# A decoder layer on one core: another order of work in the tile pipeline of cross-attention

## What was changed

The steps stay as they are, with the same waits in each; their order in the list of each engine changes.
- VectorE: masking ahead of the scaling of the routed tile; the subtraction of the maximum directly behind the maximum, ahead of the scaling of rows; the logits' copy ahead of the division of the heads.
- ScalarE: the first guess of 1/sd directly behind the first half of the probabilities; the router's copy ahead of the queries; the exponential ahead of the second guess.
- TensorE: the router's turn behind the second half of the probabilities' turns, and its product behind the query product; both were last in the pass. The scores stay second in the pass, ahead of the heads' product.

```diff
@@ ScalarE
                 if at(PROBS):
                     probs_out(i - PROBS, 0)
+                if at(0):
+                    guesses(0, i)
                 if at(QUERY):
                     rows_out(i - QUERY)
                 if at(PROBS):
                     probs_out(i - PROBS, 1)
+                if at(ROUTE):
+                    routed_out(i - ROUTE)
                 if at(QUERY):
                     queries(i - QUERY)
-                if at(0):
-                    guesses(0, i)
                 if at(PROBS):
                     heads_out(i - PROBS)
                 if at(MIX):
                     mixed_out(i - MIX)
-                if at(ROUTE):
-                    routed_out(i - ROUTE)
+                if at(SCORE):
+                    exponential(i - SCORE)
                 if at(MIX):
                     guesses(1, i - MIX)
-                if at(SCORE):
-                    exponential(i - SCORE)
@@ VectorE
                 if at(0):
                     heads_in(i)
+                if at(SCORE):
+                    masked(i - SCORE)
                 if at(ROUTE):
                     kept(i - ROUTE)
-                if at(SCORE):
-                    masked(i - SCORE)
                 if at(0):
                     attended(i)
                 if at(SCORE):
                     maximum(i - SCORE)
+                    below_maximum(i - SCORE)
                 if at(0):
                     rows(i)
-                if at(SCORE):
-                    below_maximum(i - SCORE)
+                if at(ROUTE):
+                    logits(i - ROUTE)
                 if at(PROBS):
                     heads_divided(i - PROBS)
                 if at(MIX):
                     mixed(i - MIX)
-                if at(ROUTE):
-                    logits(i - ROUTE)
@@ TensorE
                 if at(PROBS):
                     probs_turn(i - PROBS, 1)
+                if at(ROUTE):
+                    router_turn(i - ROUTE)
                 if at(QUERY):
                     query_product(i - QUERY)
+                if at(ROUTE):
+                    router_product(i - ROUTE)
                 if at(PROBS):
                     cross_values(i - PROBS)
@@
                 if at(MIX):
                     mixed_product(i - MIX)
-                if at(ROUTE):
-                    router_turn(i - ROUTE)
-                    router_product(i - ROUTE)
```

## The program it belongs to

```python
x = _layernorm(x + attn(x))                 # x: 2 x 1024 x 256; the last product of attn is "@ wo"
# cross-attention, 16 heads of 16 columns, 77 context rows
q = split_heads(x @ Wq + bq); k = split_heads(ctx @ Wk + bk); v = split_heads(ctx @ Wv + bv)
logits = einsum('bhqd,bhkd->bhqk', q, k) / 4 - mask * FMAX
o = einsum('bhqk,bhkd->bhqd', softmax(logits), v)
x = _layernorm(x + merge(o) @ Wo + bo)
# experts: top 2 of 8 by x @ router_w.T, silu(x @ gate.T) * (x @ up.T) @ down.T, each expert's
# output times the mean weight of its tokens; sum over experts
x = _layernorm(x + ffn(x))
```

## Baseline

| | before |
|---|---|
| median of 3 runs | 1197.68 us (1195.85 to 1198.91) |
| profiled execution | 1198.7 us, span 1196.8 us |
| TensorE matmul / VectorE / ScalarE busy over the span | 81% / 60% / 55% |
| granted TensorE clock, mean | 0.896 |
| 586 to 612 us (two passes of the pipeline, about): TensorE / VectorE / ScalarE / GpSimd busy | 20.41 / 14.81 / 12.08 / 7.59 us of 26 |
| masking steps of the 16 tiles | from 485.0 to 678.4 us |

### Its profile

One profiled execution on the slowest core, in us unless ns is written; L12 is line 12 of the kernel. 1 busy time (PEld: TensorE's weight loads), 2 busy tenths in 40 slices (PEclk: granted clock), 3 DMA queues, 4 the chain that ended last, 5 costly groups with the idle time before them and its releaser, 6 DMA issues.

```text
span 1196.8 us, 22735 instructions
## 1 busy us (share of the span) xinstructions
PE 974.1 (81%) x8268; PEld 790.7 (66%) x8268; DVE 716.9 (60%) x1137; ACT 656.5 (55%) x931; POOL 355.1 (30%) x439
## 2 busy tenths in 40 slices
PE   4566999997664997777877752899999999999990
PEld 3443444446443775566666631899999999999980
DVE  5885101104798997556565538667766766766732
ACT  3355888895454553354444422565665665675533
POOL 1340000000547554223222102233343344343321
PEclk9787999999887998798888765899999999999995
DMA  7000000002000000000000024567657666667515
GB/s 215 1 0 1 1 1 1 2 1 70 1 0 2 0 0 1 1 1 19 2 18 1 18 89 151 215 188 241 194 183 236 202 184 228 207 195 214 165 18 149
DMA packets 38382, 102.20 MB, mean 85 GB/s; under 512 B 6699, under 2 KB 27768, under 8 KB 29496
## 3 DMA queue, kind: packets, MB, share of 16 engines
q1 hardware_dynamic: 29496, 89.40, 21.6%
q0 software_dynamic: 8832, 12.06, 5.5%
HBM read 89.00 MB, written 12.45 MB: 85 GB/s over the span
## 4 chain that ended last, share of the span: by engine, by line
PE 66%; DVE 13%; issue 9%; ACT 7%; POOL 3%; DMA 2%; DVEq 0%; SPq 0%; ACTq 0%; POOLq 0%
PE PS L1766 11%; PE PS L1768 11%; PE PS L1767 11%; PE PS L1488 6%; PE PS L1474 5%; PE PS L1671 3%; PE PS L1445 3%; PE PS L1632 2%; PE PS L1549 2%; PE PS L1647 1%; ACT CPT L745 1%; PE PS L1522 1%; PE PS L1472 1%; PE PS L1524 1%; PE PS L1459 1%
## 5 line engine op out<-in xcount | busy, mean ns | idle before, releaser
L1766 PE MATMUL PS<-XH,WH 128*128 128x256 f32 x736 | 212.1, 288 | 1.7 <-DVE XL L1353 1.4
L1767 PE MATMUL PS<-XL,WH 128*128 128x256 f32 x736 | 209.8, 285 | 0.0
L1768 PE MATMUL PS<-XH,WL 128*128 128x256 f32 x736 | 209.8, 285 | 0.0
L1349 DVE TENSOR_TENSOR WL<-RAWW,WH 128x2048 fp32r<-128x2048 f32 x69 | 157.8, 2288 | 28.1 <-ACT WH L829 28.1
L685 ACT ACTIVATE RS<-PS 128x1024 f32<-128x1024 f32 x144 | 140.0, 1022 | 22.8 <-PE PS L1488 19.4
L1766 PEld LDWEIGHTS PS<-XH,WH 128*128 128x128 f32 x736 | 143.1, 194 | 2.3 <-DVE XL L1353 1.8
L1767 PEld LDWEIGHTS PS<-XL,WH 128*128 128x128 f32 x736 | 143.1, 194 | 0.0
L1768 PEld LDWEIGHTS PS<-XH,WL 128*128 128x128 f32 x736 | 142.9, 194 | 0.0
L829 ACT CAST WH<-RAWW 128x2048 fp32r<-128x2048 f32 x69 | 131.1, 1900 | 16.4 <-DMA RAWW<-in_experts 16.4
L840 ACT ACTIVATE SG<-PS 128x512 f32<-128x512 f32 x92 | 55.1, 598 | 118.8 <-PE PS L1768 117.8
L1361 DVE TENSOR_TENSOR HF<-SG,PS 128x512 f32<-128x512 f32 x92 | 62.9, 683 | 86.7 <-ACT SG L840 86.7
(11 more groups left out here) (241 smaller groups left out, 2102.9 us busy)
## 6 DMA issues: line engine op xcount, KB each, us to landing
RAWW<-in_experts SPq DMA_DIRECT2D x69, 1024.0 KB, 4.9
X<-in_x SPq DMA_DIRECT2D x4, 512.0 KB, 5.5
OA<-in_x SPq DMA_DIRECT2D x4, 512.0 KB, 3.7
XD<-X SPq DMA_DIRECT2D x4, 512.0 KB, 2.9
YA<-X SPq DMA_DIRECT2D x4, 512.0 KB, 5.3
X<-YA SPq DMA_DIRECT2D x4, 512.0 KB, 5.6
out<-X SPq DMA_DIRECT2D x4, 512.0 KB, 3.0
XR<-XD,NOW POOLq DMA_INDIRECT x46, 4.3
```

Source lines behind the costliest of these rows:

```text
L1349: dve.tensor_tensor(WL[par][:, w, :], RAWW[:, w, :], WH[par][:, w, :].bitcast(F32), ALU.subtract).then_inc(s_wlo, 1)
L1766: pe.matmul(into, hs, hm, start=start, stop=False, skip_group_check=True)
L1767: pe.matmul(into, hs, lm, start=False, stop=False, skip_group_check=True)
L1768: return pe.matmul(into, ls, hm, start=False, stop=stop, skip_group_check=True)
```

## Measured

The kernel now needs 2.9% less time.

The changed kernel takes 1163.39 us (median of 4 runs, 1162.84 to 1164.88) against 1198.3 us (median of 4 runs, 1195.85 to 1199.18); the ratio is 0.9714, with a 95% interval of 0.9696 to 0.9732. It is 34.9 us faster. I had predicted 1172 us and a range of 1162 to 1188 us.

The account below looks back on a forecast made before the run. A ring through all engines was taken to bound the kernel; 0.95 + 1.1 + 1.3 - 1.2 = 2.15 us a pass, times 11 is 24 us, plus 2 us in the tail, gave 1172 us, range 1162 to 1188 us.

Parts of the forecast that it names:

- the ring of the engines: Tile pipeline's full passes: no engine alone but a ring through all bounds the 13.55 us pass; two seam hand-overs go away.
- The late sum: Seam between passes: VectorE, busy with maximum subtraction and head division, adds the output product late; removing this gives about 0.95 us.
- The logits ahead of the next pass: Seam between passes: router logits come early and no longer hold TensorE, scores follow the addition directly; about 1.1 us a pass.
- its work in the middle: Router's turn, copy and product, now mid-pass ahead of the values; a cost, about 1.2 us together with the head division.
- the head division's wait: VectorE's head division now waits for TensorE; a cost, within the about 1.2 us shared with the router's work.
- the three terms without the clock: Per full pass: late addition 0.95 us, early logits 1.1 us, less 1.2 us for router's work and head division.
- The clock: Heads' product at granted clock 0.50 behind the thin seam: filled seam brings full clock, about 1.3 us, first probabilities' turn included.
- The passes that fill the pipeline: Passes ahead of the 11 full ones (i = 5 to 15): the forecast's sum had no gain for them.
- The tail: Pipeline's end: exponential no longer behind the guess, TensorE's waits of about 1.6 us go in two passes; 2 us gain.

## Review

### Why the prediction was right in direction and its gain a quarter too small

**The cause.** The kernel went from 1198.3 to 1163.4 us because a pass of the tile pipeline went from 13.55 to 10.93 us. Of these 2.62 us, 1.62 us are the clock of TensorE: the kernel before, given nothing but ten useless turns in the thin stretch at the end of each pass, had passes of 11.93 us and took 1175.8 us. The other 1.0 us is shorter waiting in the ring of the engines: 11.93 - 11.26 = 0.67 us with the subtraction of the maximum early, and 11.26 - 10.93 = 0.33 us with the router's work early on top of it. The step that does most is the subtraction of the maximum, moved to where VectorE had waited 4 us for 1/sd: alone it gave passes of 11.26 us and a kernel of 1167.0 us, 30.8 us of the 34.9 us. The early masking, guess and exponential add nothing in a settled pass: with them and without the router's move it is 11.26 us too. The whole change with the router's work alone put back took 1164.6 us.

**The late sum: right, and more central than I had it.** I said that VectorE would no longer be 1.0 us late to the output sum, and gave it 0.95 us a pass beside the clock. It is 0.03 us late instead of 1.01 us. At the full clock that is worth 0.67 us. I counted it as one gain beside others; with the subtraction of the maximum alone moved, TensorE's wait for the logits fell from 0.91 to 0.26 us and the granted clock stayed at 1.00 in the settled passes, so that this one step gave 2.29 us a pass (13.55 to 11.26 us), most of it the clock.

**The logits ahead of the next pass: mis-sized as a gain of its own.** I gave 1.1 us a pass to the router's earlier place and charged 1.2 us for its work in the middle and for the head division's wait. The scores do start 0.57 us after the start of the sum instead of 1.56 us. But with only the router's work moved the pass is 11.89 us; against 11.93 us, the pass at full clock with the old order, that is 0.04 us. VectorE then waits 1.38 us for 1/sd at a step ahead of the masking, and TensorE 0.77 us for the masking. On top of the other moves it is worth 11.26 - 10.93 = 0.33 us. My net for the three terms without the clock, 0.95 + 1.1 - 1.2 = 0.85 us, is near the measured 1.0 us; the shares in it were wrong. I also put the use of VectorE at 8.9 us a pass; the view has 14.81 us busy in 26 us, which is 7.7 us a pass. No term rested on it.

**The clock: right, and priced too low.** I expected the full clock in the heads' product and the turn after it, and priced it at 1.3 us. The granted clock there went from 0.50 (1.2 GHz) to 1.00, and the price is 1.62 us: the heads' product from 2.08 to 1.13 us, the first turn of the probabilities from 1.57 to 1.04 us, the scores from 1.00 to 0.81 us. Ahead of the low stretch the engine worked 0.61 us of 1.80 us (594.00 to 595.80). The Trainium skill, "TensorE: Matmul & The Clock Gate", section "What's actually happening", says that the clock follows how busy TensorE has been recently. By that rule, the traces agree: the low stretch follows the thinnest stretch of the pass, and filling that stretch with work of no use removes it. The longest idle time of TensorE that the timeline shows there is 0.91 us.

**The passes that fill the pipeline: the term that was missing.** I multiplied 2.15 us by the 11 full passes, 24 us, added 2 us for the tail, and put the passes ahead at nothing. The eleven full passes gave 26.8 us, since a settled pass gained 2.62 us and not 2.15 us (the first of them only 0.6 us). But from the masking of pass 2 to that of pass 5, while the pipeline fills, another 5.9 us came, the largest part of the 8.9 us by which the forecast fell short. How firm the 5.9 us are is not shown: a kernel with the same order in these passes gained 8.4 us there (33.47 to 25.08 us).

**The tail: right in sum, with a cost that I did not have.** I expected 2 us from the exponential, which no longer stands behind a guess. From the masking of pass 16 to the last logits the kernel gained 2.5 us (46.1 to 43.6 us). TensorE's matmuls had waited 1.46, 0.84 and 1.58 us for an exponential at the end of the pipeline; now only one weight load waits, 0.28 us. But the stretch behind the last masking lost 0.5 us. The router's early place puts the last output product behind the router's turn of the tile before it, which waits for 1/sd, with TensorE idle for 3.30 us; the two last output products are 8.2 us apart. With the router's work last again in the passes 16 to 20 alone they were 4.8 us apart, and the stretch from the masking of pass 15 to the last logits took 50.9 us instead of 54.6 us. With only the router's work moved the drain grew from 33.3 to 41.3 us; that is the main reason why that kernel took 1191.1 us though its passes were 1.7 us shorter. So the router's move as a whole gives next to nothing here (1163.4 us with it, 1164.6 us with it put back): it gives 0.33 us in a settled pass, some 3.6 us in eleven, but the stretch behind the last masking takes 33.8 us with it and 29.7 us without.

**What stays open.** That the change gets its full clock from the same closed gap as the single step and as the fill is inferred from the clock of 1.00 in the settled passes of all these kernels and from gains that do not add up: with the subtraction early and the seam filled the pass was 11.49 us, no shorter than with the subtraction early alone. The changed kernel was not run with its clock held low.

### What to carry to other kernels

When several engines hand work to each other in a ring, put a long step where its engine waits anyway, and out of the place where another engine's result is due: one 1.4 us step moved so gave 30.8 us here. Look at the granted clock right behind the thinnest stretch of a repeated pass, and test it with useless work in that stretch; what it gives back tells about what another closing of the gap is worth by the clock, and such gains are not to be added (here 1.62 and 2.29 us a pass alone, 2.06 us together). An order that is right for full passes can be wrong where the pipeline drains: count fill and drain by themselves.

### What the runs showed of the hardware that I had not expected

A GpSimd step of one column becomes nearly eight times as long while VectorE subtracts the maximum, an operation with both inputs in SBUF. Timeline of the changed kernel, under the subtraction and then under the masking:

```profile
571.77 1.44 DVE L1165 TENSOR_TENSOR CLG<-CLG,CMX 128x1232 f32<-128x1232 f32 x1
571.78 1.49 POOL L537 TENSOR_SCALAR slope<-slope 128x1 f32<-128x1 f32 x1
...
578.55 1.44 DVE L1154 TENSOR_TENSOR CLG<-PS,MF 128x1232 f32<-128x1232 f32 x1
...
579.42 0.19 POOL L537 TENSOR_SCALAR slope<-slope 128x1 f32<-128x1 f32 x1
```

The step takes 1.48 or 1.49 us in the eleven passes in which it falls under the subtraction, and 0.19 us elsewhere. In the kernel before it was GpSimd's addition of the bias that fell into the subtraction, with 1.85 us instead of the 0.72 us that it takes in the changed kernel. During the masking, which has an input in PSUM, the steps kept their 0.19 us. The Trainium skill, "SBUF — State Buffer", section "SBUF: two separate sides", says that VectorE and GpSimd share a pair of ports as an exclusive lock, which a VectorE operation with two SBUF inputs takes against a GpSimd operation that reads SBUF. By that rule, the trace agrees. It cost little here: VectorE's scaling of rows waited 0.36 us for the delayed 1/sd.

Added work on TensorE in the thin stretch made the kernel faster by 1.7% (ratio 0.9829, 0.9808 to 0.985), and it cost 0.23 us a pass where the clock was full without it.
